# Attention and mixture of experts on one core: a rewritten preparation, units written out, scatters and transfers cut smaller

## The edit

It rewrites the preparation, writes units 4 to 11 out, and spreads scatters and transfers:

- `normalise` writes directly to `xn_all`; `keep_rows` is gone. `xnT`, the products with cosine and sine, the sums and the high parts have two sets of buffers, in place of tiles not yet used. The projections alternate between two PSUM pairs, the other two are free for score items. The four sequences are written out.
- Nine of the 20 score items of unit 0 are made and read during sequences 2 and 3 (`PREPARED`).
- The tokens are counted after both parts of the routing's first half, and TensorE multiplies ones where it would wait (`keep_warm`, 128x512 in bf16, counts in `WARM`).
- The slots are zeroed in four transfers, each behind the loading of a stack.
- Units 4 to 11 are written out on all engines (`all_units`, and ScalarE's loop). The loop over the experts' tiles stays.
- The scatters go over units 0 to 11 (`SCATTERS`), the expert weights over units 1 to 4 in eight transfers (`load_expert`), x for `acc` in four transfers during the experts (`ACC_AT`). The first four tiles are loaded only at the start of the experts.

```diff
@@ all_units
-    with eng.Fori(1, B - 1) as b:
-        for r in range(G):
-            unit(b * G + r, r)
+    for u in range(G, LAST):
+        unit(u, u % G)
@@ tables
+        PREPARED = {(2, "k"): 1, (2, "ks"): 1, (2, "v"): 1, (3, "logits"): 1, (3, "q"): 1, (3, "qs"): 1, (3, "k"): 1,
+                    (3, "ks"): 1, (3, "v"): 1}
+        WARM = [28, 30, 1, 6, 16]
+        ACC_AT = [0, 3, TILES - 4, TILES - 2]
+        SCATTERS = [[1, 0, 0, 3, 1, 0, 0, 1]] * 4 + [[1, 0, 0, 2, 1, 0, 0, 1]] * 8
@@ SyncE
+            def zero_slots(i):
+                tiles = slice(i * TILES // 4, (i + 1) * TILES // 4)
+                sp.dma_start(slots_in_d.rearrange("(j p) c -> p j c", p=P)[:, tiles, :],
+                             zeros.unsqueeze(1).broadcast_to([P, TILES // 4, C])).then_inc(s["slots_zeroed"], 16)
...
-                if isinstance(u, int) and u == 1:
-                    sp.dma_start(early[:], w_experts).then_inc(s["experts_loaded"], 16)
...
                 store_heads(u, 0)
+                load_expert(u, 0)
                 if more(u, 1):
                     store_max_rows(u + 1, (r + 1) % 4)
...
                 store_heads(u, 1)
+                load_expert(u, 1)
+            def load_expert(u, half):
+                if 1 <= u <= E // 2:
+                    e = 2 * (u - 1) + half
+                    sp.dma_start(early[:, e * WIDE:(e + 1) * WIDE], w_experts[:, e * WIDE:(e + 1) * WIDE]
+                                 ).then_inc(s["experts_loaded"], 16)
...
-            def before_tiles():
-                load_acc()
+            def experts():
+                sp.wait_ge(s["scattered"], 16 * 2 * NT)
                 for j in range(4):
                     load_tile(j, j)
-            def experts():
                 all_tiles(sp, tile)
...
             for b in range(B):
                 keep_parts(b)
...
+                if b < 3:
+                    load_ones(b)
+                    load_stacks(b, b)
+                zero_slots(b)
@@ VectorE
             def sine(b, made, used, written, ps, r):
                 dve.wait_ge(s[made], b + 1)
-                if past(b):
-                    dve.wait_ge(written, 16 * PARTS * b)
-                v.tensor_tensor(r, ps, sin_s, ALU.mult).then_inc(s[used], 1)
+                if b >= 2:
+                    dve.wait_ge(written[b % 2], 16 * PARTS)
+                v.tensor_tensor(r[b % 2], ps, sin_s, ALU.mult).then_inc(s[used], 1)
...
+            for b in range(1, B):
+                early_items(b, "logits")
+                cos_q(b)
+                early_items(b, "q")
+                sin_q(b)
+                early_items(b, "qs")
+                if b == 1:
+                    normalise(3)
+                cos_k(b)
+                early_items(b, "k")
+                sin_k(b)
+                early_items(b, "ks")
+                early_items(b, "v")
@@ TensorE
+            def keep_warm(n, to):
+                for _ in range(n):
+                    mm(bank[:, to, :], ones_b[:], ones_b[:].unsqueeze(1).broadcast_to([P, CK, P]), start=True, stop=True)
...
+            keep_warm(WARM[1], 3)
+            count_tokens()
+            for n in range(sum(PREPARED.values()), NI):
                 score_item(0, 0, n)
+                keep_warm(WARM[2], 3)
+            keep_warm(WARM[3], 3)
             turn_max(0, 0)
...
+            keep_warm(WARM[4], 3)
             pe.wait_ge(mrow_stored[0], mrow_count(0, 0))
             pe.wait_ge(s["routed"], 1)
@@ ScalarE
+            for b in range(B):
+                high(b, 0)
+                keep_values(b)
+                if b + 1 < B:
+                    turned(b + 1)
...
+                high(b, 1)
+                if b + 1 < B:
+                    keep_logits(b + 1)
+                    clear_stack(b + 1)
+            act.wait_ge(s["rt_shifted"], 1)
+            nc.scalar.activation(rt[1], rt[0], ACT.Exp).then_inc(s["rt_exped"], 1)
...
-            with act.Fori(1, LAST) as u:
+            for u in range(1, LAST):
                 unit(u)
```

More of the change, by code:

```diff
@@ L282, in plan_of, with items_at @@
             return (plan_0 if isinstance(u, int) and u == 0 else plan)[j]
+        PREPARED = {(2, "k"): 1, (2, "ks"): 1, (2, "v"): 1, (3, "logits"): 1, (3, "q"): 1, (3, "qs"): 1, (3, "k"): 1,
+                    (3, "ks"): 1, (3, "v"): 1}
+        def items_at(b, stage):
+            keys = list(PREPARED)
+            if (b, stage) not in PREPARED:
+                return range(0)
+            first = sum(PREPARED[k] for k in keys[:keys.index((b, stage))])
+            return range(first, first + PREPARED[b, stage])
+        WARM = [28, 30, 1, 6, 16]
         HALFWAY = (LAST + 1) * MI + sum(ahead == 2 for step in plan for ahead, _ in step)
@@ L616, in unit @@
                             stage_v(u + 1, (r + 1) % 2)
-                        if isinstance(u, int):
+                        if u < LAST:
+                            for i in share_of(SCATTERS, u, d):
+                                scatter(i)
+                        else:
                             for i in share_of(TRANSFERS, r, d):
-                                scatter(i) if u < G else gather(i)
+                                gather(i)
             def before_last():
@@ L746, in _ @@
             unit(LAST, LEAD)
-            with act.Fori(LAST + 1, UNITS) as u:
+            for u in range(LAST + 1, UNITS):
                 unit(u)
@@ L805, in _ @@
             row_stats(1)
+            normalise(1)
+            dve.wait_ge(s["tab_loaded"], 16 * 2)
+            cos_q(0)
             row_stats(2)
+            sin_q(0)
+            normalise(2)
+            cos_k(0)
             row_stats(3)
-            dve.wait_ge(s["tab_loaded"], 16 * 2)
-            sequence(0)
-            with dve.Fori(1, B - 1) as b:
-                sequence(b)
-            sequence(B - 1)
+            sin_k(0)
+            for b in range(1, B):
[11 more added lines that the diff above has]
+                early_items(b, "v")
             k = Steps(dve, s["rt_step"])
@@ L1065, in sequence @@
                 for t in range(T):
[L1066 removed]
+                    last = nc.tensor.transpose(pair[0][:, t * P:(t + 1) * P], xn_all[:, b * T + t, :], ident)
                 last.then_inc(s["xnT_made"], 1)
[L1068 to L1076 removed]
@@ L1077, in sequence, with project_rows, early_items @@
-                pe.wait_ge(s["qs_used"], b + 1)
+            def project_rows(b, w, ps, made):
+                for c in range(2):
+                    last = mm(pair[ps][:, c * HALF:(c + 1) * HALF], w_proj[:, w, :],
+                              xnTs[b % 2][:, c * HALF:(c + 1) * HALF], start=True, stop=True)
+                last.then_inc(s[made], 1)
+            def early_items(b, stage):
+                for n in items_at(b, stage):
+                    if n == 0:
+                        pe.wait_ge(stack_loaded[0], stack_count(0, 0))
+                        pe.wait_ge(s["consts_ready"], 1)
+                    score_item(0, 0, n)
```

339 lines of the change are left out of this document (169 added, 170 removed).

## The program it belongs to

```python
xn = _layernorm(x, axis=-1)
# attention: 16 heads of 8 channels, rope, causal
q, k, v = xn @ Wq.T, xn @ Wk.T, xn @ Wv.T          # reshaped to heads
q, k = _rope(q, k)
attn = softmax(where(causal, -inf, q @ k.T * scale))
att = (attn @ v) @ Wo.T
# experts: 8 experts of 128 -> 512 -> 128, the two most probable for each token
probs = softmax(xn @ router_w.T); top_w, top_idx = top_k(probs, 2)
y_e = relu(xn @ w1[e].T + b1[e]) @ w2[e].T + b2[e]
out = x + att + sum_k top_w[k] / (sum(top_w) + 1e-9) * y_{top_idx[k]}
```

## Baseline

| | us |
|---|---|
| median of 3 runs | 820.54 |
| the profiled execution, its own time | 819.88 |
| its span in the trace | 817.9 |
| TensorE busy | 704.2 (86%) |
| VectorE busy | 577.7 (71%) |
| ScalarE busy | 448.5 (55%) |
| GpSimd busy | 258.5 (32%) |
| GpSimd, one add or subtract of 128x1024 in the preparation | 2.35 |
| ScalarE, one copy of 128x1024 from PSUM to xnT | 1.0 |
| VectorE, statistics of one sequence (1.64 + 0.64) | 2.3 |
| a transfer of parts (512 KB), issue to landing, shortest | 4.1 |

### One profiled run, no edit

The page is one execution under the profiler, slowest core; times in us unless marked ns, Lnnn a source line. Parts: engine busy times, 40 slices in busy tenths (PEclk is TensorE's granted clock), DMA queues, the critical chain, the costliest instruction groups (busy, mean ns, idle before and its releaser), DMA issues.

```text
span 817.9 us, 19208 instructions
## 1 busy us (share of the span) xinstructions
PE 704.2 (86%) x5654; PEld 418.5 (51%) x5654; DVE 577.7 (71%) x977; ACT 448.5 (55%) x1089; POOL 258.5 (32%) x305
## 2 busy tenths in 40 slices
PE   2887337689799999999789999899999999989897
PEld 1455323334344445444334435499999983534344
DVE  5454289688577788788577788666666667999434
ACT  3722010266466676666556676667666655657541
POOL 3344240266557512111102112100000006767731
PEclk9988555599989999999989999999999998999689
DMA  8045968315653263134032133022222225111724
GB/s 232 32 135 136 194 145 245 59 48 92 242 93 70 63 169 58 17 63 57 14 58 39 26 61 52 16 61 68 70 67 67 68 70 78 45 46 47 176 74 138
DMA packets 60743, 71.40 MB, mean 87 GB/s; under 512 B 9790, under 2 KB 47902, under 8 KB 60474
## 3 DMA queue, kind: packets, MB, share of 16 engines
q1 hardware_dynamic: 56588, 62.18, 33.5%
q0 software_dynamic: 4096, 8.40, 3.8%
HBM read 41.11 MB, written 26.67 MB: 83 GB/s over the span
## 4 chain that ended last, share of the span: by engine, by line
PE 56%; DVE 6%; ACT 6%; DMA 2%; issue 2%; POOL 1%; SPq 0%; ACTq 0%; DVEq 0%; POOLq 0%
PE bank L1142 16%; PE bank L1157 15%; PE bank L1199 8%; PE bank L1217 8%; ACT probs L702 6%; PE bank L1118 5%; DVE mx L864 4%; PE bank L1125 2%; DMA k_high<-slots_out_d,slot 1%; DMA stack<-mrow 1%; PE bank L1208 1%; PE bank L1240 1%; PE bank L1254 1%; POOL k_high L591 1%; DVE xn_all L932 1%
## 5 line engine op out<-in xcount | busy, mean ns | idle before, releaser
L702 ACT ACTIVATE probs<-bank 128x512 f32<-128x512 f32 (+3 forms) x768 | 318.6, 493 | 238.6 <-PE bank L1142 235.8
L864 DVE TENSOR_REDUCE mx<-bank 128x2 f32<-128x1024 f32 (+3 forms) x320 | 344.4, 1114 | 81.1 <-PE bank L1125 68.8
L1142 PE MATMUL bank<-stack 64*128 64x512 f32 (+3 forms) x768 | 240.7, 443 | 40.5 <-ACT probs L702 21.3
L1142 PEld LDWEIGHTS bank<-stack 64*128 64x128 f32 x768 | 109.7, 193 | 221.7 <-ACT probs L702 159.0
L608 POOL TENSOR_SCALAR_AFFINE_SELECT probs<-probs 128x512 f32<-128x512 f32 x128 | 81.6, 639 | 440.6 <-ACT probs L702 440.2
L1118 PE MATMUL bank<-stack 64*128 64x512 f32 (+3 forms) x768 | 178.9, 405 | 6.1 <-DVE mx L864 5.9
L1157 PE MATMUL bank<-probs,vst 128*32 128x512 f32 (+3 forms) x1536 | 171.2, 519 | 1.8 <-POOL probs L608 1.6
L1118 PEld LDWEIGHTS bank<-stack 64*128 64x128 f32 x768 | 89.1, 201 | 14.0 <-DVE mx L864 13.2
L1199 PE MATMUL bank<-tiles_s,staged 128*128 128x128 f32 x576 | 77.9, 278 | 0.8 <-ACT tiles_s L707 0.8
L1125 PE MATMUL bank<-masks_b 64*128 64x128 bf16 (+1 forms) x1024 | 77.9, 219 | 0.0
L1217 PE MATMUL bank<-staged,q_high 128*128 128x128 f32 x576 | 76.2, 275 | 0.5 <-DVE k_high L965 0.5
(11 more groups left out here) (116 smaller groups left out, 434.6 us busy)
## 6 DMA issues: line engine op xcount, KB each, us to landing
stack<-parts_d SPq DMA_DIRECT2D x96, 128.0 KB
slots_in_d<-probs SPq DMA_DIRECT2D x1, 4608.0 KB, 20.5
tiles_s<-slots_in_d SPq DMA_DIRECT2D x72, 64.0 KB, 1.8
slots_out_d<-k_high SPq DMA_DIRECT2D x72, 64.0 KB, 1.5
early<-in_w_experts SPq DMA_DIRECT2D x1, 4112.0 KB
parts_d<-early SPq DMA_DIRECT2D x8, 512.0 KB, 5.1
stack<-parts_d SPq DMA_DIRECT2D x64, 64.0 KB
heads_d<-xnT SPq DMA_DIRECT2D x124, 18.0 KB
```

The costliest lines, as they stand in the source:

```text
L702: nc.scalar.activation(probs[n % 3][:, h, q0:HALF], st_of(at)[:, 0:HALF - q0], ACT.Exp, scale=SCALE).then_inc(s["probs_made"], 1)
L864: v.tensor_reduce(to, src.rearrange("p g (a k) -> p g a k", k=w), AX_X, ALU.max, negate=True).then_inc(s["scores_read"], 1)
L1142: mm(st_of(at)[:, 0:HALF - q0], kstk[r][g][:, hp, kb * P:(kb + 1) * P], qstk[r][g][:, hp, c * HALF + q0:(c + 1) * HALF], start=True, stop=True
```

## Timing with the edit

New time over old: 0.9715, so faster.

The changed kernel takes 796.68 us, the median of 4 runs (796.41 to 798.68), against 820.68 before in the same runs: a ratio of 0.9715, 95% interval 0.9694 to 0.9736. It is faster by 24 us where 41.4 had been forecast; the range (765 to 798) holds it by little more than 1 us. The profiled execution took 798.68 us with a span of 796.9, so 21.0 us are to be found between the spans.

A forecast was written before the change was run, and what follows sets the result against it. TensorE was taken to bind units and experts, leaving time ahead of unit 0 and in three stalls. Gains 30.3 (to first score) + 2 + 8.6 + 8.0 - 7.5 = 41.4; 819.9 - 41.4 = 778 us, range 765 to 798.

The forecast's parts named there:

- The sequences: Preparation ahead of unit 0: second buffer sets and no row copies end the last sine at 79.3 us, 17.3 us earlier.
- sequences not faster: Rival, in the preparation: the clock falls between bursts or parts queue behind zeroing, the 17 us are lost, 795 us; chance 0.13.
- a sequence over 18 us: Sign in the preparation that would show the forecast wrong; cosines were to come 13 to 17 us apart.
- The routing chain: Between last sine and first score item: an earlier exponential and less GpSimd splitting leave 17.0 of 20.8 us.
- The maxima: Score items of unit 0 after the chain: nine of 20 move into the sequences, 14.0 of 23.3 us remain.
- Units 0 to 11: Attention units: warming gains 2 us in unit 0, split weight transfers gain 8.6 us in units 1 and 2.
- The loop written out: Units 4 to 11 as straight code: the stall at the start of unit 8 goes, 8.0 us gained.
- The start of the experts: Late loading of the first tile: 4.0 us of idle TensorE and 3.5 us of low clock, 7.5 us lost.
- Slower by a fetch in each unit: Rival: straight code is fetched anew in each of eight units, 8.0 us each, giving 842 us; chance 0.03.
- the experts start free: Rival, at the experts' start: no loss, the clock holds and SyncE is through earlier, 772 us; chance 0.15.
- the stall of unit 8 stay in straight code: Rival: unit 8's stall belongs to fetching code, not the loop, and its 8 us remain, 786 us; chance 0.12.
- the maxima inside the sequences displace what they save: Rival, in the preparation: the early maxima could just displace the chain, 787 us; chance 0.04.

The follow-up runs named there:

- warm_more: The changed kernel with more multiplications of ones in TensorE's waits (sequences 0 and 1, counting, first scores); 787.97 us.
- no_early: The changed kernel without maxima inside the sequences, all 20 score items of unit 0 after the counting; 805.3 us.
- one_set: The changed kernel with each sine waiting until all parts of the sequence before are written, so the second buffer set has no effect; 798.8 us.
- no_warm: The changed kernel without any of its multiplications of ones (WARM all zero); 798.72 us.
- one_weight: The changed kernel with the experts' weights in a single 4.1 MB transfer in unit 1, ahead of its first heads; 802.9 us.
- pe_loop: The changed kernel with TensorE's units 4 to 11 in a hardware loop again, two rounds of four units, other engines written out; 804.9 us.
- tiles_ahead: The changed kernel with scatters in units 0 to 10 and the first four tiles loaded in unit 11 behind its first heads; 789.6 us.

## Review

### Why the forecast was right or wrong

**What bounds the kernel now.** Right: time was to be had ahead of unit 0 and in three stalls, and all of the gain but 1.6 us came from there. "What exceeds that is a stall" held for the three places. That 796.68 lies in the range is owed to its end at 798, made for sequences that are not faster; the sum itself is off by 19 us, and 8.3 us of them belong to a term that no rival named.

**The sequences.** This is the step that failed by most. "At full clock its work for one sequence is ... together 11.8 us", and the starts of the cosines (38.6, 55.4, 70.8, last sine 79.3) were all worked out at that clock, though the same stretch had been granted 0.81. It was granted 0.80 again; the cosines came at 45.6, 66.3 and 84.5. Even the first came at 21.75 and not at 18.1: TensorE was at 0.50 from 15 to 21 us, and with the clock held in warm_more it came at 18.33. In the changed kernel TensorE waited 3.1, 3.5 and 3.4 us for xnT of sequence 0 and for the values of sequences 0 and 1, and the clock was low behind each. warm_more fills these waits and gets to 83.8. The remaining 4.5 us fit the two falls it did not stop: from 51 to 60 and 72 to 78 us TensorE was busy throughout at mean clocks of 0.62 and 0.72, an estimate of some 5 us lost. The nine early items have a part too: without them (no_early) the last sine came 4.5 to 9.3 us earlier, where the sum had 2.6 and 1.5 us for them. The 5.24 us for a normalisation beside GpSimd was close (4.21), the stack was never late, and the forecast's own rival, sequences not faster (0.13, 795), is nearly what happened. By the forecast's own sign, a sequence over 18 us was to be wrong, and all three were over it: 23.8, 20.7 and 18.2 us.

The sum has slips of tenths that change nothing: 16 records by 0.45 are 7.2 and not 7.0, 55.4 with 13 and 2.6 gives 71.0 and not 70.8, and 23.3 less 9.6 is 13.7 and not 14.0. How 13 becomes 16.8 by a slow normalisation is not worked out in it.

"The waits like that of 14.31 us go" was right, its reason ("everything of one sequence has a second set") was not: one_set.

**The routing chain.** 17.0 forecast, 16.0 measured. The 30 multiplications were hidden, as said, but ended at 101.9, with 4.39 us of idle TensorE behind them, and the clock fell.

**The maxima.** 14.0 forecast, 15.3 measured. "VectorE's reads bind, so a warming matmul between items is hidden" failed by a little. TensorE in order of time, first in the changed kernel, then in warm_more:

```profile
113.25 0.79 PE L1191 MATMUL bank<-stack 64*128 64x512 f32 x2
113.98 0.61 PE L1114 MATMUL bank<-ones_b 128*128 128x512 bf16 x1
114.52 0.80 PE L1191 MATMUL bank<-stack 64*128 64x512 f32 x2
```

```profile
107.22 0.50 PE L1195 MATMUL bank<-stack 64*128 64x512 f32 x2 [0.31 <-DVE mx L839]
107.66 0.39 PE L1114 MATMUL bank<-ones_b 128*128 128x512 bf16 x1
108.36 0.50 PE L1195 MATMUL bank<-stack 64*128 64x512 f32 x2 [0.31 <-DVE mx L839]
```

At the lower level an item and its multiplication follow each other without a gap, 1.27 us apart (113.25 to 114.52); at the upper one TensorE waits 0.31 us for VectorE's read and the items come 1.14 us apart (107.22 to 108.36). no_warm has the lower level (0.50) without the multiplication:

```profile
115.43 0.79 PE L1191 MATMUL bank<-stack 64*128 64x512 f32 x2 [0.34 <-DVE mx L839]
116.56 0.80 PE L1191 MATMUL bank<-stack 64*128 64x512 f32 x2 [0.34 <-DVE mx L839]
```

Again TensorE waits for VectorE, and the items are 1.13 us apart. So VectorE's reads bind at either level, and it is the multiplication at the lower one that makes TensorE the slower: it was not hidden, and cost 1.6 us over the eleven items.

**Units 0 to 11.** Unit 0: 2 forecast, 1.0 measured, and warm_more shows that more multiplications ahead of it hold the clock little longer (39.4). Unit 1 and 2: the waits went; one_weight gives 6.2 of the 8.6 us to the single transfer.

**The loop written out.** Right about the gap: it is gone, and pe_loop brings it back on TensorE alone. The gap in pe_loop is 3.06 us at the one place where TensorE's loop of four units goes back, and 4.4 us of time. The Trainium skill (Advanced Engine Details and Errata, Control Flow Timing) gives about 108 ns for a compare-and-branch; the gap measured here is 28 times that. What was left out is the term that took all of it back: "unit 3, straight already, took the same 29.19" was true of TensorE, VectorE and GpSimd, but ScalarE was in its loop from unit 1 on. Unit 0, the only whole one with straight ScalarE, was slow for other reasons and hid it. The 16.6 us forecast for the stalls of units 1 to 11 were there; 11 units by 0.75 us are the 8.3 us missing, a term that the sum put at nothing.

**The start of the experts.** The gap is 4.12 us (4.0 forecast), the clock cost 1.8 (3.5 forecast), by tiles_ahead.

**Rivals.** Slower by a fetch in each unit did not happen. Nor did the experts start free, nor did the stall of unit 8 stay in straight code. That the maxima inside the sequences displace what they save (0.04) was true in large part: of 13.6 us they took off the items' stretch, 3.2 were left at the first score (no_early).

### What to carry to other kernels

When an engine's loop is written out, look at what stood between its waits: a register operation may have carried one of them, and two constant waits ahead of one exponential cost 0.74 us a unit here, some 60 ns for each of its 12 steps, or 0.11 us for each of the 7 that lie on the path. Cost TensorE's work in a stage at the clock that the trace grants there, not at full clock, unless the gaps that lower it are shown to go. And price a removed wait by what was queued ahead of the transfer, not by how many buffers there are.

### What was not expected of the hardware

TensorE's clock fell with no wait of over 1.2 us in the 17 us before. In warm_more it was at the upper level until 51 us; what came before were the values, eight transposes, a wait of 1.14 us and the router's matmuls of 8 columns:

```profile
48.50 1.04 PE L1121 MATMUL bank<-const_s,xn_all 128*128 128x128 f32 x8
50.67 2.69 PE L1143 MATMUL bank<-w_router,xnT 128*128 128x8 f32 x16 [1.14 <-ACT xnT L673]
```

It fell again between sequences 2 and 3, in warm_more (72 us) and in the changed kernel (81 us). And six kernels with the same preparation ended it at 88.1 to 92.9 us; from 12 us to the last sine the two slowest, the changed kernel and pe_loop, were granted 0.77, the others 0.78 to 0.84. No run shows whether anything else had a part in it.
